# Sharing the last layer norm of a two-layer program between VectorE, ScalarE and GpSimd

## The diff under test

For tiles 10 to 15 ScalarE computes mixed * rstd + (-mean * rstd) with one instruction for each tile, and GpSimd multiplies by gamma and adds to the residual, two tiles at a time. VectorE computes the bias -mean * rstd for all tiles with one small instruction more, does the Newton step before any of the tiles' work, and then does tiles 0 to 9 with a lag of one tile in place of three. SyncE waits for VectorE and, for the last two transfers, also for GpSimd.

```diff
--- before.py
+++ after.py
@@ -1899,15 +1899,18 @@
     rstd = b.carve([P, NT])
     newt = b.carve([P, NT])
     n = f"c{l}_"
-    stat, chain, root, shifted, final, written = (b.sem(n + x) for x in (
-        "stat", "chain", "root", "shifted", "final", "written"))
+    OWN = 10
+    stat, chain, root, shifted, final, written, normal, scaled, final_pool = (b.sem(n + x) for x in (
+        "stat", "chain", "root", "shifted", "final", "written", "normal", "scaled", "final_pool"))
     with nc.Block() as block:
         @block.sync
         def _(sp):
             out = io["out"].rearrange("(t p) d -> p t d", p=P)
             for c in range(NCH):
 
-                sp.wait_ge(final, TC * (c + 1))
+                sp.wait_ge(final, min(OWN, TC * (c + 1)))
+                if TC * (c + 1) > OWN:
+                    sp.wait_ge(final_pool, (TC * (c + 1) - OWN) // 2)
                 sp.dma_start(out[:, c * TC:(c + 1) * TC, :], b.x[:, c * TC:(c + 1) * TC, :]).then_inc(written, 16)
             sp.wait_ge(written, 16 * NCH)
 
@@ -1918,6 +1921,10 @@
             act.activation(rstd[:, :], var[:, :], ACT.Ln).then_inc(root, 1)
             act.wait_ge(root, 1)
             act.activation(rstd[:, :], rstd[:, :], ACT.Exp, scale=-0.5).then_inc(root, 1)
+            act.wait_ge(chain, 9)
+            for t in range(OWN, NT):
+                act.activation(xn[:, t, :], mixed[:, t, :], ACT.Identity, bias=newt[:, t:t + 1],
+                               scale=rstd[:, t:t + 1]).then_inc(normal, 1)
 
         @block.vector
         def _(dve):
@@ -1938,25 +1945,37 @@
             dve.wait_ge(chain, 3)
             dve.tensor_tensor(var[:, :], var[:, :], mv[:, :, 1], ALU.add).then_inc(chain, 1)
 
-            for t in range(NT):
+            dve.wait_ge(chain, 4)
+            dve.wait_ge(root, 2)
+            dve.tensor_tensor(newt[:, :], rstd[:, :], rstd[:, :], ALU.mult).then_inc(chain, 1)
+            dve.wait_ge(chain, 5)
+            dve.tensor_tensor(newt[:, :], newt[:, :], var[:, :], ALU.mult).then_inc(chain, 1)
+            dve.wait_ge(chain, 6)
+            dve.tensor_scalar(newt[:, :], newt[:, :], -0.5, 1.5, ALU.mult, ALU.add).then_inc(chain, 1)
+            dve.wait_ge(chain, 7)
+            dve.tensor_tensor(rstd[:, :], rstd[:, :], newt[:, :], ALU.mult).then_inc(chain, 1)
+            dve.wait_ge(chain, 8)
+            dve.scalar_tensor_tensor(out=newt[:, :], in0=mv[:, :, 0], scalar=-1.0, in1=rstd[:, :], op0=ALU.mult,
+                                     op1=ALU.mult).then_inc(chain, 1)
+
+            for t in range(OWN):
                 dve.scalar_tensor_tensor(out=xn[:, t, :], in0=mixed[:, t, :], scalar=mv[:, t, 0:1], in1=b.gamma,
                                          op0=ALU.subtract, op1=ALU.mult).then_inc(shifted, 1)
-                if t == 3:
-                    dve.wait_ge(chain, 4)
-                    dve.wait_ge(root, 2)
-                    dve.tensor_tensor(newt[:, :], rstd[:, :], rstd[:, :], ALU.mult).then_inc(chain, 1)
-                    dve.wait_ge(chain, 5)
-                    dve.tensor_tensor(newt[:, :], newt[:, :], var[:, :], ALU.mult).then_inc(chain, 1)
-                    dve.wait_ge(chain, 6)
-                    dve.tensor_scalar(newt[:, :], newt[:, :], -0.5, 1.5, ALU.mult, ALU.add).then_inc(chain, 1)
-                    dve.wait_ge(chain, 7)
-                    dve.tensor_tensor(rstd[:, :], rstd[:, :], newt[:, :], ALU.mult).then_inc(chain, 1)
-                    dve.wait_ge(chain, 8)
-                if t >= 3:
-                    for o in range(t - 3, t - 2 if t < NT - 1 else NT):
-                        dve.wait_ge(shifted, o + 1)
-                        dve.scalar_tensor_tensor(out=b.x[:, o, :], in0=xn[:, o, :], scalar=rstd[:, o:o + 1],
-                                                 in1=b.x[:, o, :], op0=ALU.mult, op1=ALU.add).then_inc(final, 1)
+                for o in range(max(0, t - 1), t if t < OWN - 1 else OWN):
+                    dve.wait_ge(shifted, o + 1)
+                    dve.scalar_tensor_tensor(out=b.x[:, o, :], in0=xn[:, o, :], scalar=rstd[:, o:o + 1],
+                                             in1=b.x[:, o, :], op0=ALU.mult, op1=ALU.add).then_inc(final, 1)
+
+        @block.gpsimd
+        def _(pool):
+            for n, t in enumerate(range(OWN, NT, 2)):
+                pool.wait_ge(normal, 2 * (n + 1))
+                pool.tensor_tensor(xn[:, t:t + 2, :], xn[:, t:t + 2, :],
+                                   b.gamma.rearrange("p (a d) -> p a d", a=1).to_broadcast([P, 2, D]), ALU.mult
+                                   ).then_inc(scaled, 1)
+                pool.wait_ge(scaled, n + 1)
+                pool.tensor_tensor(b.x[:, t:t + 2, :], b.x[:, t:t + 2, :], xn[:, t:t + 2, :], ALU.add
+                                   ).then_inc(final_pool, 1)
 
 
 # ---- launch: one core; inputs and outputs as the reference has them ----
```

## What the kernel has to compute

```python
mean = out.mean(axis=-1, keepdims=True)
var = ((out - mean) ** 2).mean(axis=-1, keepdims=True)
out = (out - mean) * jax.lax.rsqrt(var + LN_EPS) * gamma + beta
...
x = x + out
```

## Where the time went without the edit

| what | value |
|---|---|
| median of 3 runs | 2241.88 us (2240.65 to 2243.89) |
| the profiled execution's own time | 2242.65 us |
| its span, first to last instruction | 2239.6 us |
| VectorE's first instruction of this stage starts | 2216.30 us into the span |
| statistics of 16 tiles | 5.49 us |
| last VectorE instruction ends | 2236.3 us into the span |
| output transfer of 512 KB, issue to landing | 2.9 us (median of four) |
| granted TensorE clock, mean | 0.936 |

### Profiler output for the unedited kernel

The page is one execution under the profiler, slowest core; times in us unless marked ns, Lnnn a source line. Parts: engine busy times, 40 slices in busy tenths (PEclk is TensorE's granted clock), DMA queues, the critical chain, the costliest instruction groups (busy, mean ns, idle before and its releaser), DMA issues. The chain is left out here.

```text
span 2239.6 us, 34435 instructions
## 1 busy us (share of the span) xinstructions
PE 2027.7 (91%) x12728; PEld 1044.1 (47%) x12728; DVE 1338.1 (60%) x2189; ACT 1218.0 (54%) x1709; POOL 629.8 (28%) x315
## 2 busy tenths in 40 slices
PE   7699999999999669998759999999999986799994
PEld 5322222322322569998412333333333326799993
DVE  6488888888887512221658887887887716211114
ACT  3399989889898101110324776776776761333331
POOL 2466666666566211111140000000000005322221
PEclk9899999999999579999767999999999995999997
DMA  8412121121210656664820000000000008666663
GB/s 256 161 76 95 46 96 54 52 89 51 94 50 1 217 204 222 212 214 132 228 71 1 16 8 8 16 8 15 8 13 4 1 1 258 195 177 182 185 186 110
DMA packets 115036, 224.65 MB, mean 100 GB/s; under 512 B 15448, under 2 KB 80088, under 8 KB 108856
## 3 DMA queue, kind: packets, MB, share of 16 engines
q1 hardware_dynamic: 98280, 201.30, 26.9%
q0 software_dynamic: 11808, 16.57, 4.0%
q10 hardware_dynamic: 4784, 4.59, 0.6%
HBM read 153.56 MB, written 68.34 MB: 99 GB/s over the span
## 5 line engine op out<-in xcount | busy, mean ns | idle before, releaser
L975 DVE TENSOR_SCALAR arena<-psum 128x1024 f32<-128x1024 f32 x416 | 492.9, 1220 | 118.1 <-PE psum L939 118.1
L1270 ACT ACTIVATE arena<-psum 128x512 f32<-128x512 f32 x832 | 435.0, 603 | 231.1 <-PE psum L1178 230.6
L1205 DVE TENSOR_REDUCE arena<-psum 128x1 f32<-128x802 f32 (+1 forms) x512 | 481.6, 986 | 125.8 <-PE psum L1148 124.1
L842 POOL TENSOR_TENSOR arena<-arena 128x2048 f32<-128x2048 f32 x112 | 402.6, 3600 | 228.9 <-DVE arena L975 228.9
L891 PE MATMUL psum<-arena 128*32 128x512 f32 x3328 | 400.4, 597 | 2.7 <-ACT arena L1006 2.5
L1006 ACT ACTIVATE arena<-arena 128x2048 f32<-128x2048 f32 x208 | 383.7, 1896 | 1.0 <-POOL arena L842 1.0
L1741 PE MATMUL psum<-arena 128*128 128x128 f32 x2720 | 318.9, 278 | 3.4 <-DVE arena L1830 3.4
L1741 PEld LDWEIGHTS psum<-arena 128*128 128x128 f32 x2720 | 318.0, 194 | 7.5 <-issue 4.6
L1148 PE MATMUL psum<-arena 99*128 99x512 bf16 (+2 forms) x1024 | 274.9, 352 | 30.5 <-DVE arena L1205 16.0
L1178 PE MATMUL psum<-arena 102*128 102x512 bf16 x832 | 268.2, 386 | 5.0 <-ACT arena L1270 3.0
L939 PE MATMUL psum<-arena 96*128 96x512 bf16 x832 | 225.3, 385 | 11.1 <-DMA arena<-q_parts 10.0
(11 more groups left out here) (187 smaller groups left out, 1291.9 us busy)
## 6 DMA issues: line engine op xcount, KB each, us to landing
arena<-in_w SPq DMA_DIRECT2D x55, 1024.0 KB, 5.0
arena<-in_w SPq DMA_DIRECT2D x23, 2048.0 KB, 7.9
sorted_in<-xnT SPq DMA_DIRECT2D x64, 512.0 KB, 5.1
arena<-q_parts SPq DMA_DIRECT2D x192, 64.0 KB, 2.2
arena<-k_parts SPq DMA_DIRECT2D x24, 416.0 KB, 8.0
arena<-sorted_in SPq DMA_DIRECT2D x62, 129.0 KB, 2.1
q_parts<-arena SPq DMA_DIRECT2D x24, 256.0 KB, 2.3
k_parts<-arena SPq DMA_DIRECT2D x12, 416.0 KB, 3.5
```

The costliest lines, as they stand in the source:

```text
L842: pool.tensor_tensor(unit(ering, place(c, v, NE)), p, p, ALU.mult).then_inc(squared_pool, 1)
L975: dve.tensor_scalar(unit(pring, place(c, v, NN))[:, 2 * QC * (i % 2):2 * QC * (i % 2 + 1)], pair(i), 1.0, 1.0, ALU.add, ALU.max).then_inc( ...
L1205: dve.tensor_reduce(mx2[:, m // 2, m % 2:m % 2 + 1], slot[k][:, 0:hi - lo], AX.X, ALU.max).then_inc(mread, 1)
L1270: act.activation(ring[:, i % NW, :], b.bank[i % NS1][:, :], ACT.Exp).then_inc(exped, 1)
```

## On the chip

The kernel needs nearly the same time, 0.16% more.

| | before | changed |
|---|---|---|
| median of 20 runs | 2241.87 us (2238.96 to 2246.30) | 2245.61 us (2243.54 to 2252.58) |
| ratio | | 1.0016, 95% interval 1.0009 to 1.0022 |
| profiled execution's own time | 2242.65 us | 2245.92 us |
| its span | 2239.6 us | 2243.9 us |
| the last stage: first VectorE instruction to the end of the span | 23.3 us | 27.4 us |

The change makes the program slower by 0.16%, about 3.7 us. The stage starts at 2216.52 in the new trace and at 2216.30 in the old one, so that all but 0.2 us of the 4.3 us between the spans lies in the last stage: 2.1 us up to the end of VectorE's work, and 2.0 us in the tail.

A forecast was written before the change was run, and what follows sets the result against it. VectorE alone set the old end; after the change GpSimd would be last: first pair ready near 2225.4, plus 8.9 us, ends at 2234.3, about 1.9 us earlier, hence 2240.0 us, range 2237.4 to 2243.0.

The forecast's parts named there:

- the tail: End of the last stage, after the last tiles: the last transfer still follows its tiles by the same 3 us or so.
- within 0.2%: Whole program: measured time within 0.2% of the time before, 4.5 us; chance 0.90.
- VectorE's 20 tile instructions: Last stage, after the small instructions: 20 of 0.40 us bring VectorE's end to about 2232.5, 3.8 us earlier.
- the new order: Last stage: four tile instructions move behind the Newton step; five small ones of about 0.2 us follow the root, to 2224.5.
- Its rival: Last stage: VectorE's dense stream slows GpSimd's instructions to 2 us each; time about 2243.3 us; no separate chance given.
- GpSimd's price: Last stage, tiles 10 to 15: six instructions of 1.46 us and some 0.1 us for semaphores, 8.9 us.
- GpSimd's end: Last stage: GpSimd is last, from a first pair ready near 2225.4 to 2234.3, about 1.9 us before the old end.

## Looking back

### Why the prediction was wrong

The prediction was 2240.0 us, 1.9 us under the old time, in a range of 2237.4 to 2243.0; measured were 2245.61 us, 3.7 us over it. The chance of 0.90 for "within 0.2%" went to what happened, but neither the direction nor the range held. That band was met by luck: the forecast missed by 5.6 us, more than the 4.5 us that 0.2% are, and only because it stood on the other side of the old time did the result stay inside.

**The main cause: VectorE is stopped by GpSimd's instructions.** The prediction counted VectorE's 20 tile instructions at 0.40 us each, 8.0 us, gave GpSimd's work beside them no price on VectorE, and had VectorE end 3.8 us earlier. That step failed. While GpSimd worked, six VectorE instructions took 1.40 us each from one to the next, 6.0 us more than counted, and VectorE ended at 2238.60 in place of 2232.5. Both tensor operands of these instructions lay in SBUF. With one of the two in PSUM, and nothing else changed but a copy of gamma that ScalarE makes ahead, VectorE's instructions started 0.39 us apart beside the same GpSimd work; the stage shrank from 27.4 to 21.1 us, and the whole kernel took 2238.57 us, 0.9986 of the time before (0.9975 to 0.9996). Without GpSimd's work VectorE was as quick. So the twelve instructions taken off VectorE saved 12 x 0.40 = 4.8 us, and the six that GpSimd did in their stead cost it 6.0. Some 0.7 us more, which the prediction had reckoned with, went to the new order: VectorE now sits idle for 0.6 us until ScalarE's root is there, where four tile instructions used to run, and it has one small instruction more.

**The prediction saw contention, but on the wrong engine.** Its rival had GpSimd slowed to 2 us an instruction by VectorE and ending last, for 2243.3 us. GpSimd took 1.32 to 1.50 us, against 1.26 alone, and ended 4.2 us before VectorE. The loser here was the engine with the short instructions, which waited out most of a long one each time.

The old trace had a sign of it. At 46 to 49 us GpSimd adds a bias over 128x1024 while VectorE takes statistics; the timeline there, of the kernel before:

```profile
46.29 2.35 POOL L499 TENSOR_TENSOR x_res<-x_res,bo 128x1024 f32<-128x1024 f32 x1
46.61 0.41 DVE L604 TENSOR_TENSOR arena<-psum,arena 128x256 f32<-128x256 f32 x1
46.94 1.39 DVE L173 BATCH_NORM_STATS2 stats<-x_res 128x6 f32<-128x256 f32 x4
48.37 0.30 DVE L178 TENSOR_TENSOR mv<-stats 128x4 f32<-128x4 f32 x1
```

An addition with an operand in PSUM and the one-operand statistics run on beside GpSimd, at 0.41 us and at 0.35 us from one to the next. The first with two operands in SBUF, a tiny one, lasts 0.30 us and ends at 48.67, just behind GpSimd (46.29 + 2.35 = 48.64), where the same kind of instruction takes 0.15 us right after it. A clearer sign stands later in the same trace, at the start of the second layer:

```profile
1123.95 2.35 POOL L499 TENSOR_TENSOR x_res<-x_res,bo 128x1024 f32<-128x1024 f32 x1
1124.01 2.31 DVE L180 TENSOR_TENSOR var<-stats 128x4 f32<-128x4 f32 x1
```

This instruction of 128x4 takes 0.16 us without company and 2.31 us here. It starts 0.06 us after GpSimd's starts and ends 0.02 us after GpSimd's ends. The trace of the changed kernel shows at the same place that one tensor operand is no safe sign by itself:

```profile
1116.92 4.24 POOL L508 TENSOR_TENSOR arena<-arena 128x512 f32<-128x512 f32 x4 [10.46 <-ACT arena L551]
...
1119.12 1.02 DVE L183 TENSOR_SCALAR mv<-mv 128x4 f32<-128x4 f32 x1
```

The TENSOR_SCALAR reads a single tensor of 128x4 from SBUF and takes 0.17 us alone. What sets it apart from the statistics, which read one tensor from SBUF too and were not held, was not tried.

The Trainium skill, page "SBUF — State Buffer", section "Who interferes with whom", says that a VectorE instruction with two SBUF inputs contends with a GpSimd instruction that reads SBUF, and that one with at most one SBUF input does not, as long as it runs outside what the page calls the 2-port perf modes. The changed kernel and the run with the PSUM operands agree: 1.48 us against 0.48. Whether the TENSOR_SCALAR ran in such a mode no run here shows. The same page of the Trainium skill, section "SBUF: two separate sides", says that whichever of the two starts first gets the shared pair of ports for the whole instruction, and the other fully blocks. The traces agree to about 0.2 us: the instruction of 2.31 us ended with GpSimd's, and the six of the last stage, of 0.48 us when alone, ended 0.27 to 0.29 us behind GpSimd's. Their loss was 1.0 us and not GpSimd's full 1.32 to 1.50 us, since they also started 0.12 to 0.28 us behind it.

**GpSimd's price was too high, to no effect.** It was taken as 1.46 us an instruction plus semaphores, half of a 128x1024 one. Alone it is 1.26 us, 1.29 us from one to the next, 7.7 us for six in place of 8.9. In the changed kernel, slowed a little by VectorE, the six took 8.5 us from 2225.86 to 2234.36. That GpSimd's end was forecast right, at 2234.3, is luck: it began 0.5 us late and took 0.4 us less. With VectorE's operands in PSUM GpSimd ended 16.9 us after the stage's start, which is 3.1 us before VectorE did in the old kernel.

**The tail was taken as constant and grew by 2.0 us.** The prediction had the last store land about 3 us behind its tiles, as before, since the transfer before it would have had 1.9 us of start. In the old kernel the four stores were issued 2 to 3.2 us apart, and 3.3 us after the last VectorE instruction the program ended. VectorE has now only ten tiles, and does them one after another to the end, so that the stores of tiles 4 to 7, 8 to 11 and 12 to 15 are issued within 1.7 us; at 345 GB/s their 1.57 MB take 4.6 us, and the tail is 5.3 us. The last one is issued 0.5 us behind VectorE's end in place of 0.0, and the slowest landed after 4.4 us in place of 2.9. With the second and third of the four stores left out the tail was 3.5. This is not the contention's doing: without GpSimd's work at all the tail was 5.2 us. Without contention the stage was 2.2 us shorter than before, while VectorE's end alone had moved by 4.1. Tiles 12 to 15 were ready at 2234.36, but their store waits for VectorE's tenth tile as well and comes last in the order; storing them ahead of the others was not tried.

The sum: VectorE's share of the stage, 15.9 us without contention, + 6.0 = 21.9 (22.1 measured, the statistics being up to 0.2 us slower in that execution), tail 3.3 + 2.0 = 5.3, together 27.4 us against 23.3.

### What to carry to other kernels

Before work is moved from VectorE to GpSimd beside it, look at what VectorE does meanwhile: for each GpSimd instruction of 128x512, one VectorE instruction with both tensors in SBUF was held up by 1.0 us, and the same instruction with one of them in PSUM did not wait at all. Count the price on both engines, and look through the old trace for the longest VectorE instructions of a kind that is short elsewhere, where the two already overlap. And where a stage ends with stores, a faster producer brings them closer together: add up the bytes that come due in its last microseconds and divide by the bandwidth that the trace shows.

### What the runs showed of the hardware that was not expected

- A VectorE instruction of 0.48 us with two operands in SBUF lasted 1.48 us whenever a GpSimd instruction of 128x512 ran, one for one; with one operand in PSUM it stayed at 0.48, though the second instruction of each tile still read one tensor from SBUF and wrote one there.
- A VectorE instruction of 128x4 with two operands in SBUF, 0.16 us alone, lasted 2.31 us beside a GpSimd addition of 2.35 us: the loss follows GpSimd's length, not VectorE's own. A TENSOR_SCALAR of 128x4 with a single tensor operand in SBUF lasted 1.02 us beside GpSimd, against 0.17 us alone.
- The turn of both engines together took 1.40 to 1.44 us, less than the 1.29 + 0.40 us of one after the other. What part of a GpSimd instruction leaves VectorE free was not tried.
- GpSimd's instructions of 128x512 took 1.26 us alone here, and 1.09 us elsewhere in the same program (other tensors); why was not tried.
- The 1.57 MB of three stores issued within 1.7 us went out at about 345 GB/s, no faster than the one of 0.52 MB before them, at 340 to 358 GB/s in its full slices.
